# Attention's gate moved into the value projection, later norms regrouped, and the tail's schedule shifted

## What was changed

Seven things are changed. (1) The clamped gate is multiplied into the value projection's weights and bias (into the finished values for the first sequence), and `take_output` adds the scaled product to x in one operation. (2) For groups 4 to 7 the second norm is two multiply-adds for each tile: (x - mean) * scale in `residual`, then * rstd + shift in `ln2_rows`. (3) VectorE's register that names a tile's expert is loaded at the end of the tile before's fetch. (4) The last rounds (TAIL, LAST_NORM, STEP_AFTER) and what hangs on them are placed on other steps, of which there is one more. (5) `tile_codes` is cut in two, on two steps. (6) The last two units are scattered at tiles 7 to 10 and 11 to 14 instead of 5 to 8 and 10 to 13. (7) The reads of results (PAIRS_AT) are issued at tiles 43, 45, 48, 51, 54, 57 instead of four at 43, then 52, 56.

```diff
-TAIL = {NT + 2: (None, ("G", NG - 2, 1)), NT + 3: (("G", NG - 2, 2), None), NT + 4: (None, ("R", 4, 0)),
-        NT + 5: (("G", NG - 1, 1), None), NT + 6: (("G", NG - 1, 2), None), NT + 7: (("R", 5, 0), None),
-        NT + 9: (("T", 1, 0), None)}
-LAST_NORM = NT + 4
-STEPS = NT + 10
+TAIL = {NT + 3: (("G", NG - 2, 1), None), NT + 4: (("G", NG - 2, 2), None), NT + 5: (("G", NG - 1, 1), ("R", 4, 0)),
+        NT + 6: (("G", NG - 1, 2), None), NT + 7: (("R", 5, 0), None), NT + 10: (("T", 1, 0), None)}
+LAST_NORM = NT + 3
+STEPS = NT + 11
...
-SCATTER_LATE = {**{t: (3, 2) for t in range(1, 4)}, **{t: (4, 2) for t in range(5, 9)}, **{t: (5, 2) for t in range(10, 14)}}
-BLANKS = 11
+SCATTER_LATE = {**{t: (3, 2) for t in range(1, 4)}, **{t: (4, 2) for t in range(7, 11)}, **{t: (5, 2) for t in range(11, 15)}}
+BLANKS = 10
-STEP_AFTER = {1: NT + 3, 3: NT + 4, 5: NT + 5, 7: NT + 6, 8: NT + 7, 10: NT + 8, 13: NT + 9}
-PAIRS_AT = {0: 43, 1: 43, 2: 43, 3: 43, 4: 52, 5: 56, 6: 62}
+STEP_AFTER = {1: NT + 3, 3: NT + 4, 5: NT + 5, 6: NT + 6, 8: NT + 7, 9: NT + 8, 11: NT + 9, 13: NT + 10}
+PAIRS_AT = {0: 43, 1: 45, 2: 48, 3: 51, 4: 54, 5: 57, 6: 62}
...
-                for t in range(GQ):
-                    ins = nc.vector.tensor_scalar(h2[:, g * GQ + t, 0:D], x_sb[:, g * GQ + t], mv2[:, g % 2, t, 0:1], rstd2[:, t:t + 1],
-                                                  ALU.subtract, ALU.mult)
...
-                link(ins)
-                link(nc.vector.tensor_tensor(rows, rows, mod_b[:, b, 2:3].to_broadcast([P, GQ, D]), ALU.mult))
-                nc.vector.tensor_tensor(rows, rows, mod_b[:, b, 1:2].to_broadcast([P, GQ, D]), ALU.add).then_inc(s("h2_ready"), 1)
+                for t in range(GQ):
+                    ins = nc.vector.scalar_tensor_tensor(h2[:, g * GQ + t, 0:D], h2[:, g * GQ + t, 0:D], rstd2[:, t:t + 1], mod_b[:, b, 1],
+                                                         ALU.mult, ALU.add)
+                ins.then_inc(s("h2_ready"), 1)
...
-                    nc.vector.scalar_tensor_tensor(o_gated[:, t], ps_o[:, t * P:(t + 1) * P], rinv[:, j:j + 1], mod_b[:, j // TPB, 0],
-                                                   ALU.mult, ALU.mult).then_inc(s("o_taken"), 1)
+                    nc.vector.scalar_tensor_tensor(x_sb[:, j], ps_o[:, t * P:(t + 1) * P], rinv[:, j:j + 1], x_sb[:, j],
+                                                   ALU.mult, ALU.add).then_inc(s("o_taken"), 1)
...
-                nc.vector.tensor_tensor(x_sb[:, j], x_sb[:, j], o_gated[:, t], ALU.add).then_inc(s("sum_made"), 1)
...
+                if g >= POOL_GROUPS:
+                    ins = nc.vector.scalar_tensor_tensor(h2[:, j, 0:D], x_sb[:, j], mv2[:, g % 2, t, 0:1], mod_b[:, j // TPB, 2],
+                                                         ALU.subtract, ALU.mult)
...
+                    nc.vector.tensor_tensor(v_sb[:, 0], v_sb[:, 0], mod_b[:, 0, 0:1].to_broadcast([P, TPB, D]), ALU.mult).then_inc(s("v_gated"), 1)
+                if i % TPB == GATE_A_STEP + 1 and i // TPB + 1 < B:
+                    b = i // TPB + 1
+                    nc.vector.tensor_tensor(wv_g[:, b % 2], wvT, mod_b[:, b, 0], ALU.mult)
+                    nc.vector.tensor_tensor(bv_g[:, b % 2], bv_bc[:], mod_b[:, b, 0], ALU.mult).then_inc(s("wv_ready"), 1)
...
+                if i == NT + 8:
+                    tile_steps(LEVELS)
+                if i == NT + 9:
+                    tile_codes(1, LEVELS)
...
-                e = expert[n] = load_expert(dve, n)
+                if n not in expert:
+                    expert[n] = load_expert(dve, n)
...
                 nc.vector.tensor_copy(w1_t[:, n % 3], row).then_inc(s("tile_weights"), 1)
+                if 2 <= n and n + 1 < ALL_TILES and n + 1 != FULL:
+                    expert[n + 1] = load_expert(dve, n + 1)
```

More of the change, by code:

```diff
@@ L274, in build @@
         c_rep = early[:, 9 * D:(9 + B) * D].rearrange("p (b f) -> p b f", b=B)
-        o_gated = sb("o_gated", [P, GQ, D])
+        wv_g = sb("wv_g", [P, 2, D])
+        bv_g = sb("bv_g", [P, 2, D])
         h2 = sb("h2", [P, NT, ROW])
@@ L338, in build @@
             "m_filled m_freed h_hi_ready h_lo_ready qk_hi "
-            "scores max_ready exp_ready turned copied output_ready o_taken sum_made h2_ready "
+            "scores max_ready exp_ready turned copied output_ready o_taken v_gated wv_ready h2_ready "
             "choice_made weight_sub weight_exp route_slots route_blanks diag_ready route_tiles blank_ready "
@@ L723, in ln2_rows @@
                 b = g * GQ // TPB
-                rows = h2[:, g * GQ:(g + 1) * GQ, 0:D]
-                for t in range(GQ):
-                    ins = nc.vector.tensor_scalar(h2[:, g * GQ + t, 0:D], x_sb[:, g * GQ + t], mv2[:, g % 2, t, 0:1], rstd2[:, t:t + 1],
-                                                  ALU.subtract, ALU.mult)
                 if g < POOL_GROUPS:
+                    for t in range(GQ):
+                        ins = nc.vector.tensor_scalar(h2[:, g * GQ + t, 0:D], x_sb[:, g * GQ + t], mv2[:, g % 2, t, 0:1], rstd2[:, t:t + 1],
+                                                      ALU.subtract, ALU.mult)
                     ins.then_inc(s("z2_ready"), 1)
                     return
-                link(ins)
-                link(nc.vector.tensor_tensor(rows, rows, mod_b[:, b, 2:3].to_broadcast([P, GQ, D]), ALU.mult))
-                nc.vector.tensor_tensor(rows, rows, mod_b[:, b, 1:2].to_broadcast([P, GQ, D]), ALU.add).then_inc(s("h2_ready"), 1)
+                for t in range(GQ):
+                    ins = nc.vector.scalar_tensor_tensor(h2[:, g * GQ + t, 0:D], h2[:, g * GQ + t, 0:D], rstd2[:, t:t + 1], mod_b[:, b, 1],
+                                                         ALU.mult, ALU.add)
+                ins.then_inc(s("h2_ready"), 1)
             def clamp(g, sgn):
@@ L781, in round_of @@
                     nc.vector.tensor_tensor(v_sb[:, who % 2, a:a + GQ], bank_of(r).rearrange("p (a b) -> p a b", a=GQ),
-                                            bv_bc[:].rearrange("p (o d) -> p o d", o=1).to_broadcast([P, GQ, D]),
+                                            (bv_g[:, who % 2] if who else bv_bc[:]).rearrange("p (o d) -> p o d", o=1).to_broadcast([P, GQ, D]),
                                             ALU.add).then_inc(s("m_freed"), 1)
@@ L816, in residual @@
                     nc.vector.reciprocal(rinv[:, j + 2:j + 3], rsum[:, j + 2:j + 3])
-                dve.wait_ge(s("sum_made"), j + 1)
                 link(nc.vector.bn_stats(stats2[:, t], x_sb[:, j]))
@@ L821, in residual @@
                     dve.wait_ge(s("h2_ready"), g - 1)
-                ins = nc.vector.bn_aggr(mv2[:, g % 2, t], stats2[:, t])
+                link(nc.vector.bn_aggr(mv2[:, g % 2, t], stats2[:, t]))
                 if t == GQ - 1:
-                    link(ins)
                     nc.vector.tensor_scalar(var2[:], mv2[:, g % 2, :, 1], EPS, None, ALU.add).then_inc(s("var2_ready"), 1)
+                if g >= POOL_GROUPS:
+                    ins = nc.vector.scalar_tensor_tensor(h2[:, j, 0:D], x_sb[:, j], mv2[:, g % 2, t, 0:1], mod_b[:, j // TPB, 2],
+                                                         ALU.subtract, ALU.mult)
+                    if t == GQ - 1:
+                        link(ins)
             def choose(g):
@@ L884, in count_tiles, with tile_steps @@
                 link(nc.vector.tensor_scalar(upto_n[:, level + 1], count[:], BIG, None, ALU.add))
-            def tile_codes(stage, levels):
+            def tile_steps(levels):
                 J = levels * E
@@ L896, in tile_codes @@
                 link(nc.vector.tensor_tensor(dif, sh[:, 1:J], sh[:, 0:J - 1], ALU.subtract))
+            def tile_codes(stage, levels):
+                J = levels * E
+                end, dif = end_t[:, 0:1 + J], step[:, 0:J - 1]
                 me = iota_p[:, stage:stage + 1]
@@ L945, in attend @@
                     take_output(products_of(i))
-                for u, at in {**COUNTED, 4: NT + 3, 5: NT + 6}.items():
+                for u, at in {**COUNTED, 4: NT + 4, 5: NT + 6}.items():
                     if i == at + 2:
@@ L953, in attend @@
                 choices(i)
-                for u, at in {1: COUNTED[1] + 2, 2: COUNTED[2] + 3, 3: NT + 5, 4: NT + 6, 5: NT + 8}.items():
+                for u, at in {1: COUNTED[1] + 2, 2: COUNTED[2] + 3, 3: NT + 3, 4: NT + 6, 5: NT + 8}.items():
                     if i == at:
@@ L961, in attend @@
                 if i == COUNTED[1] + 3:
+                    tile_steps(1)
                     tile_codes(0, 1)
                 if i == NT + 8:
+                    tile_steps(LEVELS)
+                if i == NT + 9:
                     tile_codes(1, LEVELS)
@@ L967, in attend @@
                         weights(k, 0)
-                    if i == (26, NT + 9, None)[k]:
+                    if i == (26, NT + 10, None)[k]:
                         weights(k, 1)
@@ L982, in fetch @@
             def fetch(n):
```

(13 more changed lines are left out.)

## The computation

```python
sa, ca, ga, sb, cb, gb = silu(c) @ wmod             # six rows of 128 for each sequence
ga = (2 * (ga >= 0) - 1) * maximum(abs(ga), 0.25)   # gb in the same way
h = layernorm(x) * (1 + ca) + sa
q, k, v = h @ Wq.T + bq, h @ Wk.T + bk, h @ Wv.T + bv
x = x + ga * (softmax(q @ k.T) @ v)
h = layernorm(x) * (1 + cb) + sb
top_w, top_i = top_k(softmax(h @ w_router), 2)
y = sum of top_w * (gelu(h @ w1[e] + b1[e]) @ w2[e] + b2[e]) over the two experts e
x = x + gb * y
```

## Baseline

| what | value |
|---|---|
| median of 3 runs | 361.36 us |
| the profiled execution: its own time / its span | 356.78 us / 355.0 us |
| TensorE (PE) busy | 316.5 us (89%) |
| VectorE (DVE) busy | 255.9 us (72%) |
| ScalarE (ACT) busy | 196.5 us (55%) |
| GpSimd (POOL) busy | 179.9 us (51%) |
| TensorE busy in 0 to 20 us, in 340 to 355 us | 10.76 us, 1.29 us |
| mean granted TensorE clock | 0.981 |

### Its profile

One profiled execution on the slowest core, in us unless ns is written; L12 is line 12 of the kernel. 1 busy time (PEld: TensorE's weight loads), 2 busy tenths in 40 slices (PEclk: granted clock), 3 DMA queues, 4 the chain that ended last, 5 costly groups with the idle time before them and its releaser, 6 DMA issues.

```text
span 355.0 us, 8596 instructions
## 1 busy us (share of the span) xinstructions
PE 316.5 (89%) x2454; PEld 295.6 (83%) x2454; DVE 255.9 (72%) x924; ACT 196.5 (55%) x518; POOL 179.9 (51%) x192
## 2 busy tenths in 40 slices
PE   2799999999998899989997989799999998999940
PEld 1567799989988689889997989799999998999940
DVE  4887888897897987899878867634444447788743
ACT  2355663557434374434555655367667667877631
POOL 5012103342028656177752767777897775455440
PEclk9999999999999999999999999899999999999995
DMA  6399000000000101011230223363313357436513
GB/s 192 119 274 262 0 2 0 3 1 2 0 3 30 33 8 54 0 48 45 69 90 19 62 65 81 116 156 90 88 33 91 91 164 243 123 103 195 157 40 117
DMA packets 37262, 29.00 MB, mean 82 GB/s; under 512 B 8944, under 2 KB 32752, under 8 KB 37216
## 3 DMA queue, kind: packets, MB, share of 16 engines
q1 hardware_dynamic: 32368, 19.52, 20.6%
q0 software_dynamic: 4320, 8.92, 7.6%
q10 hardware_dynamic: 528, 0.00, 0.1%
HBM read 16.41 MB, written 12.01 MB: 80 GB/s over the span
## 4 chain that ended last, share of the span: by engine, by line
PE 41%; DVE 21%; POOL 20%; issue 9%; DMA 6%; ACT 1%; DVEq 1%; SPq 1%; ACTq 0%; POOLq 0%
PE ps_o L1155 11%; POOL pairs L564 10%; POOL slots L541 5%; PE ps_t L1169 5%; PE ps_s L1225 4%; PE ps_t L1242 4%; PE ps_s L1075 3%; PE ps_s L1077 3%; POOL logits L587 3%; PE ps_s L1076 3%; DVE nmax L926 2%; DMA xs<-slots 2%; DVE h_f L766 1%; PE ps_m L1116 1%; DMA pairs<-pT,dst_i 1%
## 5 line engine op out<-in xcount | busy, mean ns | idle before, releaser
L668 ACT ACTIVATE probs<-ps_s,w_t 128x128 f32<-128x128 f32 x284 | 81.3, 369 | 41.3 <-issue 27.6
L564 POOL DMA_INDIRECT pairs<-pT,dst_i x71 | 69.2, 975 | 37.4 <-DVE pT L1011 24.4
L541 POOL DMA_INDIRECT slots<-h,slot_i x64 | 63.2, 988 | 31.7 <-issue 17.9
L1225 PE MATMUL ps_s<-xT,w_t 128*128 128x128 f32 x568 | 76.1, 277 | 3.2 <-DVE w_t L986 2.8
L1242 PE MATMUL ps_t<-w_sb,probs 128*128 x568 | 76.2, 278 | 0.9 <-ACT probs L668 0.5
L1225 PEld LDWEIGHTS ps_s<-xT,w_t 128*128 128x128 f32 x568 | 69.8, 194 | 4.1 <-issue 4.0
L1242 PEld LDWEIGHTS ps_t<-w_sb,probs 128*128 128x128 f32 x568 | 69.6, 193 | 1.4 <-issue 1.4
L1155 PE MATMUL ps_o<-v_sb,pT 128*128 128x128 f32 x512 | 62.6, 276 | 2.6 <-DVE o_gated L805 2.6
L1155 PEld LDWEIGHTS ps_o<-v_sb,pT 128*128 128x128 f32 x512 | 60.5, 192 | 5.0 <-DVE o_gated L805 3.9
L986 DVE COPY w_t<-w_sb 128x516 f32 x71 | 31.2, 440 | 39.2 <-issue 33.3
L635 ACT ACTIVATE probs<-ps_s,nmax 128x1024 f32<-128x1024 f32 x32 | 35.6, 1112 | 37.7 <-DVE nmax L926 37.6
(11 more groups left out here) (177 smaller groups left out, 414.8 us busy)
## 6 DMA issues: line engine op xcount, KB each, us to landing
xs<-slots SPq DMA_DIRECT2D x71, 65.0 KB
pT<-pairs SPq DMA_DIRECT2D x8, 512.0 KB, 5.0
x_sb<-in_L_attn_x_dram SPq DMA_DIRECT2D x4, 512.0 KB, 4.0
w_sb<-in_L_ffn_w_dram SPq DMA_DIRECT2D x1, 2048.0 KB, 14.7
out_dram<-x_sb SPq DMA_DIRECT2D x8, 256.0 KB
pairs<-pT,dst_i POOLq DMA_INDIRECT x71, 2.2
slots<-h,slot_i POOLq DMA_INDIRECT x64
slots<-blank SPq DMA_DIRECT2D x1, 520.0 KB
```

The lines of the kernel that those rows point to most:

```text
L541: nc.gpsimd.indirect_dma_start(out=slots_dram, out_offset=bass.IndirectOffsetOnAxis(ap=slot_i[:, k, first + t:first + t + 1], axis=0), in_ ...
L564: nc.gpsimd.indirect_dma_start(out=y_dram, out_offset=bass.IndirectOffsetOnAxis(ap=dst_i[:, u, 0:1], axis=0), in_=y_sb[:, u], in_offset=No ...
L668: ins = nc.scalar.activation(gT[:, t % 2, j * P:(j + 1) * P], ps_h(t)[:, j * P:(j + 1) * P], ACT.Gelu_apprx_tanh, bias=w1_t[:, t % 3, HID ...
L1225: ins = nc.tensor.matmul(ps_h(t)[:, j * P:(j + 1) * P], w1_t[:, t % 3, j * P:(j + 1) * P], xT[:, t % 3], start=True, stop=True)
```

## Measured

Run time went up by 1.1%.

| | before | after |
|---|---|---|
| median (12 runs each) | 359.24 us (355.82 to 362.49) | 362.02 us (361.46 to 364.19) |
| ratio after to before | | 1.011 (95% interval 1.0079 to 1.0142) |
| span of the profiled execution | 355.0 us | 360.3 us |
| TensorE, VectorE busy | 316.5, 255.9 us | 317.2, 250.4 us |
| mean granted TensorE clock | 0.981 | 0.968 |

A forecast was written before the change was run, and what follows sets the result against it. The prediction took TensorE to bound the kernel. Its terms, 1.9 + 1.3 + 1.8 + 0.8 + 0.7 = 6.5 us, less 1.5 us for waits elsewhere, left 5 us and 356.4 us, between 352 and 360.5 us.

The forecast's parts named there:

- a few small products: On VectorE: the change adds a few small products for the gates; no size was given.
- gives TensorE no more work: On TensorE: gated weights replace the plain ones in the same matmuls, so no work is added.
- the prediction's way to the slow side: Last units' scatter, later, holds up the second tile list's first read; TensorE stops, clock falls: 363 us; slower chance 0.09.
- the rows: TensorE's 1.9 us wait for the modulated rows should go, as they are ready sooner: 1.9 us counted.
- the list: TensorE's 2.2 us wait for weights behind the tile list should mostly go, with the list cut in two: 1.8 us.
- the clock: Behind the longest weights wait, clock 0.83 over 10 us lost 1.7 us; 0.8 us of that counted as gain.
- attention: Of TensorE's 2.6 us wait for the scaled output, 1.3 us counted as gain.
- about 9 us of busy time: On VectorE: 32 additions to x of 0.29 us are removed, nearly all off the path.
- The spread reads of results: Reads in steps of some tiles should save the 1.0 us wait for tile rows; 0.7 us counted.
- the register loads ahead: In the steady stretch, where TensorE is full, loading the register ahead brings nothing.
- The allowance of 1.5 us for waits elsewhere: Taken off the gains because later scatters and one more step press on the last units: 1.5 us.
- Slower by over 1%: Whole kernel: the outcome of a time over 1% slower, given chance 0.09.

The follow-up runs named there:

- the nearly unchanged kernel of the same session: Changed kernel with the scatters of the last two units back at tiles 5 to 8 and 10 to 13: 362.07 us, ratio 1.0065.

## Review

### Why the prediction was wrong

It gave 356.4 us (352 to 360.5) and faster by over 1% at 0.6; the kernel took 362.02 us against 359.24 us, a ratio of 1.011. (It started from 361.36 us, so it meant a ratio of 0.986.) **The gains it named were there, and together larger than it counted; two losses ate them and more. The step that failed is that the gate adds only "a few small products", with no wait put against it: TensorE's first product now waits for the gate, and that cost 7.7 us.**

**The main cause, which the prediction did not see at all:** TensorE stands 6.1 us before its first product with the values. The prediction said that the change "gives TensorE no more work" and that the gates add "a few small products". Both are true of the work and leave out the order. With the gate in the values, the clamped gate stands ahead of the first product; before, it was needed only after it. VectorE comes to the clamp when it is done with step 3's maximum and a round, at 36.13 us, and is done with the values at about 40.6 us. TensorE started that product at 33.43 us before. Then TensorE runs that product's 16 weight loads in 3.20 us, which took 1.87 us before, at a mean granted clock of 0.64 in 40 to 45 us, against 1.00 before: part of that stretch ran at the lower of its two levels, 1.2 instead of 2.4 GHz, after TensorE had executed nothing from 35 to 40 us. Step 4 came 6.5 us later, beyond the 1.1 us by which step 3 was late. With only the first sequence's gate put back on the products, the kernel took 354.31 us, a ratio of 0.9845 to the kernel before instead of 1.011, and 7.8 us less than the nearly unchanged kernel of the same session (362.07 us). The other sequences get the gate through their projection's weights, prepared steps ahead (0.28 us each for weights and bias), and show no such wait.

**The second cause, foreseen as a stop for tile rows but neither in its place nor in its mechanism:** the prediction's way to the slow side was that later scatters of the last units hold up the first read of the second list of tiles, which is tile 25, at 363 us. That 363 lies near the 362.02 us is luck: it had no loss from the gate in it, and the stop came at tile 19, which is still of the first list. TensorE does stand 6.9 us for such rows, with the granted clock at 0.50 in the 5 us behind it. But no wait stood at tile 25, and with the scatters put back in their places the kernel still took 362.07 us (GpSimd ended them no earlier there, so scatters that end earlier stay untested). What holds the rows up are eight writes of blank rows, which the queue that issues the loads sends out first, in a block of 8.65 us; the rows then also took 4.9 us to land where 2.1 us is the median. With these spread among the loads, the wait at tile 19 disappeared and one of 4.7 us came up at tile 25, where the queue waited for the large write (520 KB) to land; with the large one issued first as well, no wait for tile rows above 0.25 us was left. In steps, with the first sequence's gate back on the products: 354.31 us with the block, 351.87 us spread, 348.71 us with the large write first (the last on another chip).

The block was there before too, 8.29 us long, and cost TensorE about 0.56 us there (the rows of tiles 19 and 20 are turned 2.46 us apart instead of 1.90). The traces show two differences. The block is now issued ahead of the load of tile 19, before only ahead of that of tile 20, one tile or 1.9 us of time less: the diff moves `BLANKS` from 11 to 10, which the list of seven changes leaves out. No run put `BLANKS` alone back to 11, so how much of the loss is this move is open. And TensorE comes from the rows of tile 0 to those of tile 18 in 40.9 us, where it took 46.9 us, while the block ends 43.5 us after tile 0 instead of 45.3 us. So 6.0 us of progress ran into a block that ended only 1.8 us sooner. That part of this gain had to be given back is argued from the ledger. The one test of it, the changed kernel with the list of tiles made in one piece again, spoke against full compensation: it took 364.16 us, 2.1 us more, and there the block started 1.9 us later too.

**The gains, term by term.** The prediction counted 6.5 us and took 1.5 us off. It gave the woven tail 1.9 + 1.8 + 0.8 = 4.5 us for the rows, the list and the clock; up to tile 18 it gained 6.0 us, the wait for the rows gone, that for the weights down by 1.8 us. For attention it counted 1.3 us, and steps 4 to 31 gained 1.7 us. From VectorE it took about 9 us of busy time and put no size to the added products; the balance was 5.5 us. The spread reads of results were mis-sized most: 0.7 us was counted, after the one wait in the trace's list, and the tiles beside them gained 2.4 us (from the rows of tile 49 to the last, 42.2 us before and 39.8 us after). No run changed the reads alone, so that this gain is theirs is read from the place and not shown. That it called the register loads ahead worthless in the steady stretch agrees with the trace: tiles 25 to 48 are 1.9 us apart before and after. The allowance of 1.5 us for waits elsewhere, laid to later scatters and one more step, stood in the profiled execution for 6.5 + 8.1 us; the first of these it had no place for.

**The chances.** "Faster" at 0.6 rested on a sum of waits that the change removes. Slower by over 1% had 0.09. None of the sum's terms looked for a new first use of something late.

### What to carry to other kernels

When a factor is moved to an earlier operand, look up in the timeline when the factor is ready and when that operand is first used; here the first round had no slack, while every later one had. Writes that only have to be done some time, issued in a block on a queue that also feeds the critical engine, can be a wait that stays nearly hidden (here 0.56 us) until the rest gets faster. Spread them, with the largest first if something waits for all of them.

### What the runs showed of the hardware that was not expected

VectorE's third operation of the clamp (L739, 128x512 float32) took 1.37 us at 37.30 us and 0.43 us when it ran again at 56.4 us. At the first time GpSimd was in its subtraction from 36.95 to 38.39 us, and VectorE's operation ended 0.28 us after it; the kernel before shows 1405 and 426 ns for the same pair. GpSimd's timeline, after, to be laid beside VectorE's row of L739 shown above:

```profile
36.95 1.44 POOL L529 TENSOR_TENSOR h_lo<-h_f,h_hi 128x512 fp32r<-128x512 f32 x1 [2.11 <-ACT h_hi L608]
```

As an estimate from these rows, about 0.9 us (1.37 less 0.43) of the 6.1 us wait is this; no run took the two apart. The Trainium skill, "SBUF — State Buffer", "Who interferes with whom", says that for VectorE's modes with two ports, which a `tensor_scalar` can enter, whoever issues first gets the pair of ports shared by the two engines for the whole instruction and the other "fully blocks". By that rule the operation would have waited for GpSimd's end, and the trace agrees roughly: 0.43 us behind 38.39 us would be 38.82 us, and it ended at 38.67 us.

With the writes spread, the large blank write of 520 KB landed 5.3 us after its issue, a small one of 65 KB after 1.9 us (median). In a block the eight cost the loading queue 8.3 to 8.7 us, about 1.1 us each, though a single issue is mostly shown as 0.33 to 0.36 us. Between two of them the program has only the load of the next address into a register; that this load fills the rest is not shown.
